# A mixture-of-experts tail on one core: routing and weight pieces spread over tile steps, and eight read-back buffers finished by VectorE

## The chip, the cores and the metric

One Trainium2 chip, one of its NeuronCores. The metric is the device time of one execution in microseconds (us).

## The reference

Eight batches of 512 tokens with 256 features pass through one transformer block:

```
mod = silu(c) @ wmod                         # 8 x (6 x 256): shifts, scales and gates, per batch
h = layernorm(x) * (1 + ca) + sa
x = x + ga * attention(h)                    # 16 heads of 128, 4 key/value heads, rope, causal
h = layernorm(x) * (1 + cb) + sb
probs = softmax(h @ gate_w.T)                # 15 experts, the best 2 of each token
y = sum over the 2 choices of prob_e * (silu(h @ w1[e].T) * (h @ w3[e].T)) @ w2[e].T
z = the same with the shared expert, without a probability
x = x + gb * (y + z)
```

The inner width of an expert is 176. The gates `ga` and `gb` are kept at least 0.25 from zero.

## The kernel before

Every product is made in three float16 passes: an operand is split in a high part (ScalarE casts it) and a low part (VectorE or GpSimd subtracts the high part from the original), and `split_product` adds high x high, high x low and low x high in PSUM. So each weight and each activation has a `_hi` and a `_lo` tile.

A first phase loops over the 8 batches: project, attend 16 heads, and, one batch behind, project out, normalise a second time, route the tokens and scatter them with an indirect DMA into a table in memory (`hd`, "expert_in") that has a region for each expert, with its rows in the order of arrival. The 16th region belongs to the shared expert and takes all 4096 tokens in order. The routing of a batch is a chain over TensorE and VectorE with ScalarE's exponentials in it: logits, choice, marks (one-hot), counts by a product with a triangular matrix, destination rows; then GpSimd scatters.

A second phase, which the change is about, runs over tiles of 128 rows: 32 of the shared expert (`NSH`), then 80 routed ones (`NRT`). A routed tile's expert and start row come from a table that VectorE computes from the final counts (24 steps, `table_step`). `run_tiles` calls for each step g from -3 a function `ahead(g)` and then `tile_step`; each engine has its own version of both. A step works on four tiles at once (`stages`): `t1` transposes tile g+3, `up` makes the up-projection of tile g+2, `t2` transposes the activations of tile g+1, `dn` makes the down-projection of tile g. TensorE's order in a step is t1, up, t2, dn. ScalarE copies the high parts and takes the SiLU, VectorE makes the low parts, the gating and the result in `ys`. A shared result is multiplied by the gate `gb` (`gates`) and added to `xs` by GpSimd (`shared_add`); `ys` has 8 slots, so VectorE waits for the add of eight tiles before. A routed result is scaled by its probability and sent by GpSimd with an indirect DMA to `results` (`yd`).

The experts' weights come in eight pieces (`P2`): 0 to 3 of w1 and w3 (1.4 MB each), 4 to 7 of w2 (0.7 MB each). A piece is loaded into one of three staging buffers (`STAGE_OF`), its high part is made by ScalarE (`weights_hi`), its low part by VectorE (`weights_lo`, and `own_lo` for the shared expert's 256 columns) and by GpSimd (`down_lo`). A staging buffer is loaded again when the low part of its last piece is done. The order of each queue is written out by hand. ScalarE makes piece 0 and 1 between heads, then

```
for n in (2, 4, 3, 5): weights_hi(n)       # after the last head
if g == -3: weights_hi(6)                  # ahead(-3), ahead of the first tile's copy
if g == 0: rows_hi(2 * B - 1, 0 and 1); weights_hi(7)
```

The last batch's routing is done in `ahead`: TensorE's logits in step 2 and counts in step 6; VectorE's destinations in step 6, the table in steps 7 and 9. The first up-projection waits for the low parts of pieces 0 to 3. GpSimd's queue: low parts 4, the inverse deviation (`inverse_std`), 5, 6, 7, five shared adds, eight scatters of the last batch with four adds, sixteen pad rows (`zrow` behind each region) with eight adds, `end_scatter`, the other fifteen adds. SyncE loads the first routed tile when the pads have landed (`pads_stored`) and the scatter has ended (`batch_sent`). VectorE waits with the result of the first routed tiles for all 32 adds.

The end: when all results are sent, SyncE reads them back batch by batch, both choices, 0.5 MB each, into four buffers `yk`; the fifth batch waits until the first has been used. GpSimd adds the two choices, VectorE multiplies by the gate and adds `xs` into one of two buffers `yo`, and ScalarE's queue stores it.

Of the kernel before, what the change touches and what calls it, by code (L numbers as in the profile page):

```python
# [7 lines left out]
def adaln_moe_kernel(nc, x, c_t, wmod, wqkv_t, wo_t, gate_t, w13_t, w2_t, rope, tabc, tokc, out):  # L8
# [25 lines left out]
    B, S, D = x.shape  # L34
# [34 lines left out]
    with ctx:  # L69
# [3 lines left out]
        def sem(name):  # L73
# [107 lines left out]
        yk = sb("yk", [128, 4, 2, TT, D], fp32, p3)  # L181
        yo = sb("yo", [128, 2, TT, D], fp32, p3)
# [82 lines left out]
        gates_loaded = sem("gates_loaded")  # L265
# [5 lines left out]
        results_loaded = [sem(f"results_loaded{r}") for r in range(4)]  # L271
        choices_added, sum_gated = sem("choices_added"), sem("sum_gated")
        output_ready = sem("output_ready")
        output_stored = [sem("output_stored0"), sem("output_stored1")]
# [65 lines left out]
        def rows_bank(n, m):  # L340

            return m if n == 0 else 6 + m if n == 2 * B - 1 else 7 - m
# [19 lines left out]

        def pst1(m):
# [15 lines left out]
        def _(sp):  # L379
# [56 lines left out]
            def stage_piece(n):  # L436
                hi, lo, p, w = P2[n]
                if n < 2 * KK:
                    src = w13_t[n // 2, :, (n % 2) * w:(n % 2 + 1) * w]
# [13 lines left out]
            for n in (2, 3, 5, 6):  # L453
                sp.wait_ge(piece_lo_set, {2: 1, 3: 2, 5: 3, 6: 4}[n])
                if n == 5:
                    sp.wait_ge(head_projected, B * NH)
                    sp.wait_ge(shared_rows_stored, 16 * B)
                    for r in range(UNR):
                        load_shared(r)
                stage_piece(n)  # L460
            sp.dma_start(gates[:, :, :], mscr[:, 5 * D:6 * D].unsqueeze(0).to_broadcast([128, B, D])).then_inc(gates_loaded, 16)
# [26 lines left out]
            for b in range(B):  # L488
                if b >= 4:
                    sp.wait_ge(output_ready, b - 3)  # L490
                for k in range(2):
                    sp.dma_start(yk[:, b % 4, k, :, :], by_choice[:, k, b * TT:(b + 1) * TT, :]).then_inc(results_loaded[b % 4], 16)

        @block.gpsimd
        def _(pool):
# [135 lines left out]
            def down_lo(n):  # L631
# [3 lines left out]
                pool.wait_ge(piece_hi_set, n - 2 * KK + 1)  # L635
                pool.wait_ge(head_projected, B * NH)
# [1036 lines left out]
```

## Time and profile before

| | |
|---|---|
| median of 3 runs | 1449.62 us (1449.25 to 1450.09) |
| the profiled execution | 1449.13 us |
| its span, first to last instruction | 1447.5 us |
| granted TensorE clock, mean of the span | 0.959 |
| busy: TensorE, VectorE | 1293.9 us (89%), 1268.1 us (88%) |
| busy: GpSimd, ScalarE | 902.2 us (62%), 807.2 us (56%) |

Each time in the rows is in microseconds from the span's start unless a unit stands there. PE is TensorE's matmul, DVE VectorE, ACT ScalarE, POOL GpSimd, SP SyncE; a name as `xs L644` is the tile that is written and the line in the kernel. A clock of 1.00 is TensorE's full speed, 0.50 the lower of its two levels.

### The profile page before, as it was taken

The numbers are of one execution on the slowest core, as the hardware profiler recorded it, in microseconds if no ns is written. First come the engines' busy times: TensorE is split into PE (matmuls) and PEld (weight loads), VectorE is DVE, ScalarE is ACT, GpSimd is POOL, SyncE is SP. The second block draws the span as 40 slices with busy tenths as digits, with TensorE's granted clock in tenths as the row PEclk, the third lists the DMA queues.
The fourth block names the chain that finished last, engine by engine and source line by source line (L and its number), as shares of the span: only waits on it lengthen the run. The fifth ranks groups of instructions, "written<-read, shape, count | busy, mean of one in ns | idle before, by whom it ended". The sixth has DMA issues, their size and how long they took to land. (4 is left out here: it accounts for less than half of the span.)

```text
span 1447.5 us, 29331 instructions
## 1 busy us (share of the span) xinstructions
PE 1293.9 (89%) x9791; PEld 908.8 (63%) x9791; DVE 1268.1 (88%) x2874; ACT 807.2 (56%) x2213; POOL 902.2 (62%) x1108
## 2 busy tenths in 40 slices
PE   2869999999999999999999999999998469999950
PEld 0337766766676677667666766776666348888840
DVE  5989889999989989999999999898986567999967
ACT  3248637843882596378438825963794544444420
POOL 0465458657856774786578557747864555556555
PEclk7899999999999999999999999999999789999985
DMA  6350131123104210411231043004132624344437
GB/s 244 102 145 17 30 81 38 34 71 94 47 1 107 70 35 20 116 42 34 60 103 45 5 101 76 27 16 118 45 122 73 189 63 123 104 126 129 127 120 255
DMA packets 78654, 121.30 MB, mean 84 GB/s; under 512 B 11711, under 2 KB 49730, under 8 KB 77388
## 3 DMA queue, kind: packets, MB, share of 16 engines
q1 hardware_dynamic: 66604, 96.18, 24.4%
q0 software_dynamic: 7680, 19.06, 3.9%
q10 hardware_dynamic: 4224, 4.19, 0.8%
q8 instruction: 82, 1.34, 0.4%
q14 instruction: 64, 0.52, 0.1%
HBM read 49.96 MB, written 29.57 MB: 55 GB/s over the span
## 5 line engine op out<-in xcount | busy, mean ns | idle before, releaser
L563 POOL TENSOR_TENSOR pr<-pr,rinv 128x512 f32<-128x512 f32 (+3 forms) x512 | 361.8, 737 | 155.0 <-DVE rinv L982 154.4
L553 POOL TENSOR_TENSOR rot<-rot,rt 128x512 f32<-128x512 f32 x160 | 208.8, 1310 | 206.3 <-DMA rt<-rot 205.2
L725 ACT ACTIVATE pr<-ps,negm 128x512 f32<-128x512 f32 (+3 forms) x512 | 266.0, 536 | 96.5 <-DVE negm L977 96.0
L977 DVE TENSOR_REDUCE negm<-ps 128x1 f32<-128x512 f32 (+3 forms) x512 | 221.8, 479 | 22.9 <-PE ps L1420 22.0
L711 ACT CAST qk_hi<-rot 128x512 f16<-128x512 f32 x160 | 99.2, 620 | 237.8 <-POOL rot L553 237.6
L988 DVE SCALAR_TENSOR_TENSOR pt_lo<-ps,pt_hi 128x512 f16<-128x512 f32 (+1 forms) x384 | 215.6, 590 | 4.1 <-ACT pt_hi L733 4.1
L959 DVE TENSOR_TENSOR rot<-ps,ropes 128x1024 f32<-128x1024 f32 x160 | 194.6, 1221 | 23.7 <-PE ps L1337 16.7
L733 ACT ACTIVATE pt_hi<-ps 128x512 f16<-128x512 f32 (+1 forms) x384 | 188.0, 533 | 19.0 <-PE ps L1439 14.8
L1439 PE MATMUL ps<-ident,pr 128*128 128x128 f32 x1280 | 171.2, 277 | 16.9 <-DVE pt_lo L988 14.9
L1439 PEld LDWEIGHTS ps<-ident,pr 128*128 128x128 f32 x1280 | 139.9, 142 | 33.1 <-DVE pt_lo L988 16.5
L1335 PE MATMUL ps<-qk_hi 128*128 128x512 f16 (+3 forms) x512 | 153.7, 300 | 7.2 <-ACT pr L725 7.2
L1335 PE MATMUL ps<-pt_hi,v_hi 128*128 128x512 f16 (+3 forms) x512 | 154.5, 302 | 4.7 <-DVE lg L1089 4.1
L1336 PE MATMUL ps<-pt_lo,v_hi 128*128 128x512 f16 (+3 forms) x512 | 154.5, 302 | 0.0
L964 DVE TENSOR_TENSOR qk_lo<-rot,qk_hi 128x512 f16<-128x512 f32 x160 | 151.7, 948 | 2.7 <-ACT qk_hi L711 2.7
L1336 PE MATMUL ps<-qk_lo,qk_hi 128*128 128x512 f16 (+3 forms) x512 | 153.3, 299 | 0.0
L1337 PE MATMUL ps<-qk_hi,qk_lo 128*128 128x512 f16 (+3 forms) x512 | 153.2, 299 | 0.0
L1337 PE MATMUL ps<-pt_hi,v_lo 128*128 128x512 f16 (+3 forms) x512 | 148.0, 302 | 0.0
L1336 PE MATMUL ps<-wo_lo,qk_hi 128*128 128x256 f16 x512 | 139.6, 273 | 0.0
L1335 PE MATMUL ps<-wo_hi,qk_hi 128*128 128x256 f16 x512 | 139.6, 273 | 0.0
L1337 PE MATMUL ps<-wo_hi,qk_lo 128*128 128x256 f16 x512 | 139.6, 273 | 0.0
L1335 PE MATMUL ps<-hT_hi,wqkv_hi 128*128 128x512 f16 x320 | 123.3, 385 | 12.2 <-DVE rot L959 10.7
L1336 PE MATMUL ps<-hT_lo,wqkv_hi 128*128 128x512 f16 x320 | 123.0, 384 | 0.0
(206 smaller groups left out, 3060.5 us busy)
## 6 DMA issues: line engine op xcount, KB each, us to landing
rt<-rot SPq DMA_DIRECT2D x320, 128.0 KB, 2.4
xt<-expert_in SPq DMA_DIRECT2D x80, 130.0 KB, 2.1
yk<-results SPq DMA_DIRECT2D x16, 512.0 KB, 6.6
stage<-w_t SPq DMA_DIRECT2D x4, 1408.0 KB
expert_in<-hm_b SPq DMA_DIRECT2D x8, 512.0 KB, 6.1
xt<-expert_in SPq DMA_DIRECT2D x32, 128.0 KB, 2.3
out<-yo ACTq DMA_DIRECT2D x8, 512.0 KB, 5.0
rows_b<-mod_rows SPq DMA_DIRECT2D x8, 384.0 KB, 3.8
```

What stands on the lines that cost most here:

```text
L553: nc.gpsimd.tensor_tensor(rt1[:, r, :], rt1[:, r, :], rt2[:, r, :], ALU.subtract).then_inc(qk_rotated, 1)
L563: last = nc.gpsimd.tensor_tensor(p, p, rinv[:, slot, i:i + 1].to_broadcast([128, w]), ALU.mult)
L725: nc.scalar.activation(pr[:, slot, P_AT[i]:P_AT[i] + w], ps[:, bank, col:col + w], ACT.Exp, bias=negm[:, slot, i:i + 1], accum_out=rsum[:, ...
L733: nc.scalar.activation(pt_hi[:, h % 2, at:at + w], ps[:, bank, 0:w], ACT.Copy, scale=PSCALE).then_inc(probs_t_hi, 1)
L959: nc.vector.tensor_tensor(rot[:, r, :, :], ps[:, chunk_bank(n), :].unsqueeze(1).to_broadcast([128, 2, S]), ropes[:, :, :], ALU.mult).then_ ...
L964: nc.vector.tensor_tensor(qk_lo[:, n, :], rt1[:, n % RSLOTS, :], qk_hi[:, n, :], ALU.subtract).then_inc(qk_lo_set, 1)
L977: nc.vector.tensor_reduce(negm[:, slot, i:i + 1], ps[:, bank, col:col + 128 * (i + 1)], AX.X, ALU.max, negate=True).then_inc(max_ready, 1)
L988: nc.vector.scalar_tensor_tensor(pt_lo[:, h % 2, at:at + w], ps[:, bank, 0:w], PSCALE, pt_hi[:, h % 2, at:at + w], ALU.mult, ALU.subtract) ...
L1335: nc.tensor.matmul(dst, a_hi, b_hi, start=first, stop=False, skip_group_check=True)
L1336: nc.tensor.matmul(dst, a_hi, b_lo, start=False, stop=False, skip_group_check=True)
L1337: return nc.tensor.matmul(dst, a_lo, b_hi, start=False, stop=last, skip_group_check=True)
L1439: last = nc.tensor.transpose(ps[:, bank, col + (i - j) * 128:col + (i - j + 1) * 128], pr[:, h % GRP, at:at + 128], ident[:, :])
```

## The change

- **Order of the pieces.** Pieces 0 and 1 are now the halves of w1 and w3 that hold the shared expert, and only they are waited for ahead of the first shared tile. ScalarE makes 4, 2, 5 after the last head; pieces 6, 3 and 7 come during the shared tiles in four parts each (`PARTS`), ScalarE in steps 9 to 12, 14 to 17 and 20 to 23, VectorE's low parts of piece 3 in steps 24 to 27.
- **The last batch's routing in steps.** One modulated tile ahead of each of the steps -3 to 0, row transposes in steps 0 and 3, logits in 6, exponentials in 8, choice in 9, weights in 10, marks in 11 to 13, counts in 14, destinations in 15 and 16, the table in 17 to 23. The PSUM bank for it is bank 5; so the transposes of the activations (`pst2`) have bank 4 alone, and TensorE waits for the low part of the tile before.
- **Gates.** They are loaded in two parts among the first tile loads, and are waited for at the results of tiles 0 and 8.
- **GpSimd's queue.** Low parts 4 and 5, the inverse deviation, ten shared adds, low part 6, the scatters with four adds, the pads with eight, `end_scatter`, low part 7, the last ten adds.
- **The end.** `yk` has eight buffers, so no load waits. VectorE adds the choices, multiplies by the gate and adds `xs`, all in place; ScalarE's queue stores from `yk`.

```diff
-        yk = sb("yk", [128, 4, 2, TT, D], fp32, p3)
-        yo = sb("yo", [128, 2, TT, D], fp32, p3)
+        yk = sb("yk", [128, B, 2, TT, D], fp32, p3)
...
-              for k in range(KK) for h in range(2)]
+              for h in (1, 0) for k in range(KK)]
-        STAGE_OF = [0, 1, 0, 1, 2, 0, 1, 2]
-        STAGED = [16, 16, 32, 32, 16, 48, 48, 32]
+        STAGE_OF = [0, 1, 0, 1, 2, 1, 2, 2]
+        STAGED = [16, 16, 32, 48, 16, 32, 32, 48]
+        PARTS = 4
...
         def pst2(m):
-            return ps[0:HI, 4 + m % 2, 0:2 * 128].rearrange("p (k t) -> p k t", k=2)
+            return ps[0:HI, 4, 0:2 * 128].rearrange("p (k t) -> p k t", k=2)
...
+            sp.wait_ge(piece_lo_set, 1)
+            stage_piece(2)
+            sp.wait_ge(piece_lo_set, 2)
+            stage_piece(5)
+            sp.wait_ge(head_projected, B * NH)
+            sp.wait_ge(shared_rows_stored, 16 * B)
+            for r in range(UNR):
+                load_shared(r)
+                if r in (2, UNR - 1):
+                    of = slice(0, 2) if r == 2 else slice(2, B)
+                    sp.dma_start(gates[:, of, :], mscr[of, 5 * D:6 * D].unsqueeze(0).to_broadcast(
+                        [128, 2 if r == 2 else B - 2, D])).then_inc(gates_loaded[r // 4], 16)
             sp.wait_ge(down_lo_set, 1)
             sp.wait_ge(own_lo_set, 1)
-            stage_piece(7)
+            stage_piece(6)
...
+                if n == 12:
+                    sp.wait_ge(down_lo_set, 2)
+                    sp.wait_ge(own_lo_set, 2)
+                    stage_piece(3)
+                if n == 24:
+                    sp.wait_ge(down_lo_set, 3)
+                    stage_piece(7)
...
             for b in range(B):
-                if b >= 4:
-                    sp.wait_ge(output_ready, b - 3)
                 for k in range(2):
-                    sp.dma_start(yk[:, b % 4, k, :, :], by_choice[:, k, b * TT:(b + 1) * TT, :]).then_inc(results_loaded[b % 4], 16)
+                    sp.dma_start(yk[:, b, k, :, :], by_choice[:, k, b * TT:(b + 1) * TT, :]).then_inc(results_loaded[b], 16)
...
             down_lo(4)
+            down_lo(5)
             inverse_std(2 * B - 1)
-            for n in range(5, len(P2)):
-                down_lo(n)
-            for n in range(5):
+            for n in range(10):
                 shared_add(n)
+            down_lo(6)
             begin_scatter(B - 1)
             for j in range(2 * TT):
                 scatter(j)
                 if j % 2:
-                    shared_add(5 + j // 2)
+                    shared_add(10 + j // 2)
...
             end_scatter(B - 1)
-            for n in range(5 + TT + NE // 2, NSH):
+            down_lo(7)
+            for n in range(10 + TT + NE // 2, NSH):
                 shared_add(n)
...
-            for n in (2, 4, 3, 5):
+            for n in (4, 2, 5):
                 weights_hi(n)
...
-                if g == 3:
+                if g in (1, 4):
+                    rows_hi(2 * B - 1, g // 4)
+                if g == 8:
                     router_exps(B - 1)
+                if 9 <= g < 9 + PARTS:
+                    weights_hi_part(6, g - 9)
+                if 14 <= g < 14 + PARTS:
+                    weights_hi_part(3, g - 14)
+                if 20 <= g < 20 + PARTS:
+                    weights_hi_part(7, g - 20)
...
             for b in range(B):
+                total = yk[:, b, 0, :, :]
+                dve.wait_ge(results_loaded[b], 32)
+                nc.vector.tensor_tensor(total, total, yk[:, b, 1, :, :], ALU.add).then_inc(choices_added, 1)
                 dve.wait_ge(choices_added, b + 1)
-                total = yk[:, b % 4, 0, :, :]
                 nc.vector.tensor_tensor(total, total, gates[:, b:b + 1, :].to_broadcast([128, TT, D]),
                                         ALU.mult).then_inc(sum_gated, 1)
                 dve.wait_ge(sum_gated, b + 1)
-                if b >= 2:
-                    dve.wait_ge(output_stored[b % 2], 16 * (b // 2))
-                nc.vector.tensor_tensor(yo[:, b % 2, :, :], total, xs[:, b * TT:(b + 1) * TT, :],
-                                        ALU.add).then_inc(output_ready, 1)
+                nc.vector.tensor_tensor(total, total, xs[:, b * TT:(b + 1) * TT, :], ALU.add).then_inc(output_ready, 1)
```

## Rows read from the trace of the kernel before

**Rows 1.** The head of the page.
```profile
span 1447.5 us, 29331 instructions
```

**Rows 2.** The chain that ended last, 1130 to 1151 us: start, us, what.
```profile
1130.54 0.33 SPq L446
...
1134.67 11.35 DMA stage<-w_t
...
1150.67 0.47 PE ps L1335
```

**Rows 3.** Timeline of TensorE: start, us, engine, line, operation, in brackets idle before.
```profile
1154.76 1.04 PE L1354 MATMUL ps<-ident,hm_b 128*128 128x128 f32 x8
...
1187.68 0.48 PE L1335 MATMUL ps<-w_hi,xT_hi 128*128 128x352 f16 x1 [5.13 <-DVE xT_lo L1278]
...
1210.44 0.38 PE L1596 MATMUL ps<-ident,small 128*88 128x128 f32 x2
...
1212.43 0.38 PE L1596 MATMUL ps<-ident,small 128*88 128x128 f32 x2
...
1235.20 0.39 PE L1575 MATMUL ps<-ident,xt 128*128 128x128 f32 x2
```

**Rows 4.** Busy time by windows: PE, PEld, DVE, ACT, POOL, clock, DMA share, GB/s.
```profile
1150.00:1156.00 6.00, 5.33 (x28) 3.68 (x29) 2.21 (x6) 3.59 (x9) 4.03 (x1) 0.63 0.54 161
1174.00:1178.00 4.00, 3.49 (x29) 2.45 (x29) 3.93 (x29) 0.68 (x2) 0.72 (x1) 0.62 0.13 33
1193.50:1237.00 43.50, 43.38 (x349) 35.31 (x350) 31.72 (x91) 20.61 (x65) 23.89 (x38) 1.00 0.38 111
1240.00:1280.00 40.00, 40.00 (x324) 32.56 (x322) 37.57 (x142) 19.16 (x60) 23.49 (x40) 1.00 0.41 122
```

**Rows 5.** VectorE: timeline, and line 1127 over the span (ns min/median/max).
```profile
1172.52 0.76 DVE L1099 TENSOR_TENSOR prob<-ex,lsum 128x60 f32<-128x60 f32 x1
...
1211.26 0.42 DVE L1298 TENSOR_TENSOR aT_lo<-ps,aT_hi 88x256 f16<-88x256 f32 x1
...
L1127 DVE TENSOR_SCALAR hot<-rep x8: 222/294/816, 295.9 to 1176.7; 128x120 f32<-128x120 f32 x8
```

**Rows 6.** Busy time by windows, at the end (columns as in rows 4).
```profile
1406.00:1408.00 2.00, 0.00 (x0) 0.00 (x0) 0.00 (x0) 0.00 (x0) 2.00 (x1) 0.50 1.09 386
```

**Rows 7.** Timeline of the end.
```profile
1398.53 1.00 POOL L677 DMA_INDIRECT results<-ys,goal  x1 [0.16 <-issue]
...
1405.95 2.33 POOL L685 TENSOR_TENSOR yk<-yk 128x1024 f32<-128x1024 f32 x1 [6.42 <-DMA yk<-results]
...
1409.57 3.25 DVE L1328 TENSOR_TENSOR yo<-yk,xs 128x1024 f32<-128x1024 f32 x1
...
1443.00 1.23 DVE L1328 TENSOR_TENSOR yo<-yk,xs 128x1024 f32<-128x1024 f32 x1
```

**Rows 8.** Timeline of VectorE at the start of the tiles.
```profile
1131.72 1.22 DVE L1002 SCALAR_TENSOR_TENSOR xn<-ps,rows_b 128x1024 f32<-128x1024 f32 x1
1132.86 3.17 DVE L1179 TENSOR_TENSOR w_lo<-rt,w_hi 88x256 f16<-88x256 f32 x1
```

**Rows 9.** Timelines of ScalarE and GpSimd, 1107 to 1200 us.
```profile
1122.40 1.90 ACT L798 ACTIVATE rt<-rt 88x2048 f32<-88x2048 f32 x1
...
1166.91 1.28 ACT L751 ACT_TABLE_LOAD   x1
...
1132.17 3.57 POOL L637 TENSOR_TENSOR w_lo<-rt,w_hi 88x1792 f16<-88x1792 f32 x1
...
1139.49 1.10 POOL L521 TENSOR_TENSOR rstd<-vare,cst 128x4 f32<-128x4 f32 x1
```

**Rows 10.** Timeline of GpSimd, and DMA issues (KB each, median us to landing).
```profile
1179.95 0.19 POOL L376 TENSOR_TENSOR carry<-ident 128x1 f32<-128x1 f32 x1 [3.78 <-DVE idxs L1155]
...
1196.17 0.72 POOL L644 TENSOR_TENSOR xs<-xs,ys 128x256 f32<-128x256 f32 x1 [1.04 <-DVE ys L1305]
...
1213.44 0.54 POOL L665 DMA_DIRECT2D expert_in<-small  x1 [0.91 <-issue]
...
expert_in<-small POOLq DMA_DIRECT2D x16, 130.0 KB, 2.5
```

More of the change, by code:

```diff
@@ L264, in adaln_moe_kernel @@
         result_evacuated = sem("result_evacuated")
-        gates_loaded = sem("gates_loaded")
+        gates_loaded = [sem(f"gates_loaded{k}") for k in range(2)]
         shared_added = sem("shared_added")
@@ L361, in run_tiles, with route_bank @@
                 tile_step(g // UNR, g % UNR)
+        def route_bank(b):
+            return (LG_BANK, R_BANK) if b < B - 1 else (5, 5)
         def pst1(m):
@@ L680, in _ @@
                         oob_is_err=False).then_inc(result_sent[r], 16)
-            for b in range(B):
-                pool.wait_ge(results_loaded[b % 4], 32 * (b // 4 + 1))
-                nc.gpsimd.tensor_tensor(yk[:, b % 4, 0, :, :], yk[:, b % 4, 0, :, :], yk[:, b % 4, 1, :, :],
-                                        ALU.add).then_inc(choices_added, 1)
         @block.scalar
@@ L839, in _ @@
                 act.wait_ge(output_ready, b + 1)
[L840 to L842 removed]
+                act.dma_start(od[:, b * TT:(b + 1) * TT, :], yk[:, b, 0, :, :]).then_inc(output_stored, 16)
+            act.wait_ge(output_stored, 16 * B)
         @block.vector
@@ L896, in modulate_last @@
                 dve.wait_ge(batch_sent, b + 1)
-                for i in range(TT):
-                    dve.wait_ge(xn_set, b * TT + i + 1)
-                    nc.vector.scalar_tensor_tensor(hm_b[:, i, 0:D], xn[:, i, :], rstd[:, i:i + 1], rows_b[:, 1, :],
-                                                   ALU.mult, ALU.add).then_inc(ln2_done, 1)
+                dve.wait_ge(xn_set, b * TT + i + 1)
+                nc.vector.scalar_tensor_tensor(hm_b[:, i, 0:D], xn[:, i, :], rstd[:, i:i + 1], rows_b[:, 1, :],
+                                               ALU.mult, ALU.add).then_inc(ln2_done, 1)
             dve.wait_ge(x0_loaded, 16)
@@ L1190, in _ @@
             statistics(2 * B - 1, (B - 1) * TT)
-            modulate_last(B - 1)
-            own_lo(5)
             step = [0]
@@ L1207, in _, with table_counts @@
             cnt, tiles, cum, off, base = (tcnt[:, k, :] for k in range(5))
-            def table_columns():
+            hot0, hot1 = thot[:, 0, :], thot[:, 1, :]
+            col = [tcol[:, k:k + 1] for k in range(6)]
+            def table_counts():
                 then(nc.vector.tensor_copy(runu[:, 0:E], run[0:1, :]))
@@ L1247, in table_rows @@
                 assert step[0] == TABSTEPS
             def ahead(g):
-                if g == 0:
-                    for m in range(2):
-                        rows_lo(2 * B - 1, m)
-                    dve.wait_ge(gates_loaded, 16)
-                if g == 2:
+                if -3 <= g < -3 + TT:
+                    modulate_last(B - 1, g + 3)
+                if g in (2, 5):
+                    rows_lo(2 * B - 1, g // 3)
+                if g == 7:
                     router_logits(B - 1)
-                if g == 4:
+                if g == 9:
@@ L1526, in count @@
                 for j in range(TT):
-                    last = nc.tensor.matmul(ps[:, R_BANK, at:at + E], ones[:, :], hot16[:, j, :],
+                    last = nc.tensor.matmul(ps[:, route_bank(b)[1], at:at + E], ones[:, :], hot16[:, j, :],
                                             start=(j == 0), stop=(j == TT - 1), skip_group_check=True)
@@ L1594, in tile_step @@
                         pe.wait_ge(act_ready, n + 1)
+                        if n > 0:
+                            pe.wait_ge(act_t_lo, n)
                         for k in range(2):
-                            last = nc.tensor.transpose(ps[0:HI, 4 + m % 2, k * 128:(k + 1) * 128],
+                            last = nc.tensor.transpose(ps[0:HI, 4, k * 128:(k + 1) * 128],
                                                        hh[:, m % 2, k * HI:(k + 1) * HI], ident[:, :])
```

151 lines of the change are left out of this document (84 added, 67 removed).

## The prediction, made before the result was known

> **What bounds the kernel now.** The page comes first: one core, a span of 1447.5 us [rows 1]. The profiled execution took 1449.13 us, so 1.6 us lie around the span, and the median of the three runs shown, 1449.62, is 0.5 above it. The sum below is made on the span. The change touches nothing ahead of the last head's attention (about 1110 us), so the next views are the busy time by windows and the chain of waits from there on. They show four stretches.
>
> First, a hole. When the last head's output is projected, SyncE loads the first tiles (1130.54), yet their first up-projection starts at 1150.67. The chain runs through a weight piece, 11.35 us from issue to landing [rows 2]. The tiles are there long before, but ScalarE stands in its queue at the pieces, ahead of the tile's copy.
>
> Second, the shared tiles. One step of TensorE (transpose, up, transpose, down) takes 1.99 us when nothing holds it: two transposes of activations start at 1210.44 and 1212.43 [rows 3]. From the first up-projection to there TensorE is far from full: its clock is 0.63 and 0.62 in two windows, where from 1193.5 it is 1.00 and TensorE busy in 43.38 of 43.5 us [rows 4]. Routing and table work on VectorE stand in the way in lumps: behind the table's columns TensorE idles 5.13 us. The first routed tile is transposed at 1235.20 [rows 3].
>
> Third, the routed tiles, 80 at 1.99 us, TensorE busy in all 40 of 40 us at full clock and VectorE in 37.57 [rows 4]. That part is not changed, except that the transposes of the activations share one bank. The new wait asks for VectorE's low part of the tile before; the down-projection right behind it asks for the same now. The transposes of 1210.44 have their low part at 1211.26 to 1211.68 [rows 5], 0.75 us before the next ones at 1212.43, so I cost it at nothing; with VectorE more than 0.75 us later it would cost the excess in each step.
>
> Fourth, the end: from the last result scatter at 1398.53 [rows 7] to 1447.5, 49 us, all DMA, GpSimd adds and VectorE. Where DMA runs it moves 386 GB/s [rows 6]; 16 loads and 8 stores of 0.524 MB, 12.58 MB, are 32.6 us of pure transfer, and the rest is gaps. GpSimd's add and VectorE's two operations are slower beside each other: 3.25 us against 1.23 us for the same add [rows 7].
>
> **Step 1, the start of the tiles.** Before, the residual, 1.2 us, starts at 1131.72 behind piece 3's low part [rows 8]. In the changed order (pieces 4, 2, 5 ahead of the tiles, piece 3 in quarters later) ScalarE does piece 4 at 1110, right after the last head (2 x 1.9 us [rows 9]), piece 2 from about 1120 as now (its scaling of piece 4 follows at 1122.40), piece 5 to 1126.3, and is free when the first tile comes. VectorE then starts the residual at 1130.5, when TensorE's last projection ends, 1.2 us earlier. Next is the add of x. GpSimd's low half of piece 4 takes 3.57 us and held back VectorE's subtraction of 256 columns: it began 0.7 us behind GpSimd, ended 0.3 us behind it and is shown with 3.17 us [rows 8, 9]; here it holds the add instead. GpSimd: piece 4 to 1134.7, VectorE's add to 1135.9, piece 5 to 1139.5 (new ahead of the inverse deviation), inverse deviation 1.4 us to 1140.9. VectorE: statistics 2 us in between, one modulated tile, the first low part: the first up-projection starts at 1141.9. That is 8.7 us earlier. Bounds: 1139.5 if GpSimd gets by without collisions, 1144 if VectorE loses both turns.
>
> The Trainium skill, "SBUF — State Buffer", section "Who interferes with whom", says that a VectorE instruction with two SBUF inputs and a GpSimd one that reads SBUF exclude one another for a whole instruction, while one with a PSUM input does not contend. The 3.17 us agree. By that rule step 13's marks (below) wait for all that is left of GpSimd's 4.06 us, where their own row shows at most 0.6 us of waiting beside shorter instructions; the sum would be 1.7 us lower by that row alone.
>
> **Step 2, from there to the scatter of the last batch.** Everything of the last batch's routing is now spread over steps 0 to 16. From the first up-projection to step 0 I take 4.5 us (4.1 today from 1150.67 to the row transposes at 1154.76 [rows 2, 3], a modulated tile more): 1146.4. Then 16 steps at 1.99, 31.8; extra TensorE work of transposes, logits and counts, 2.0; the rest of the low clock, 1.0. ScalarE's exponentials sit in step 8 with two table loads of 1.28 us [rows 9], an estimate of 3.8 us in all, where ScalarE has 20.61 of 43.5 us busy [rows 4], so 1.0 us free a step; with the choice right behind it (some ten instructions of VectorE, an estimate of 1.5 us, the longest 0.76 [rows 5]) TensorE loses 3.2, and 1.0 more for a fall of the clock as at 1174 [rows 4]. Down piece 6 (4.06 us at GpSimd, by width from 3.57) comes free at step 12 and is under way when VectorE wants the one-hot marks of step 13: that instruction takes 0.22 us alone and up to 0.82 beside GpSimd's short ones [rows 5]; held like the subtraction above it waits till the end of piece 6, 2.3 (bounds 0.6 and 4). The destinations are written 1.2 us into step 16. Sum: 1146.4+31.8+2.0+1.0+3.2+1.0+2.3+1.2 = 1188.9. Today GpSimd begins this scatter at 1179.95 [rows 10]: **it gets 9 us later**, although the tiles start earlier, since it moved from step 6 to step 16. Bounds: 1182 with no stall, 1194 with twice the stalls.
>
> **Step 3, what is queued behind that.** GpSimd's order is fixed: eight scatters, sixteen pad rows, a shared add after every second. From 1179.95 the last pad is issued at 1213.44, 33.5 us later, 1.0 of it spent waiting for a result [rows 10], which is long there in the new order. SyncE may load the first routed tile only once all pads have landed, 2.5 us [rows 10], and I take the same for the load, which has their size. So the first routed tile is there at 1188.9 + 32.5 + 2.5 + 2.5 = 1226.4, and 1.1 more for SyncE's registers and for VectorE's quarters of piece 3 that hold GpSimd: 1227.5. The tiles themselves would be there at about 1187.7 + 13 x 1.99 + 5 of VectorE's table lumps (the 5.13 us of idle time and its rows, now in lumps of 0.7 to 1.8 us a step) = 1218.6. So TensorE waits some 9 us at the first routed tile for GpSimd's chain; today the pads are in 19 us ahead. Against 1235.20 the gain is 7.7.
>
> TensorE restarts cold: after the hole it ran at 0.63 for six us [rows 4], 0.37 x 6 = 2.2 us lost. I take 2.2. Shared adds 22 to 31 and piece 7 stand behind the pads; piece 7 is done at 1226 and ten adds of 0.72 at 1233 [rows 10], the result of tile 32 comes at about 1234: no further cost, 2 us if they are late. Net of steps 1 to 3: -5.5.
>
> **Step 4, the end.** The loads have eight buffers and no wait; GpSimd is out, so VectorE does 24 operations of 1.22 us [rows 7], 29.3 us, from the first landing at 1405.95 at best: 1435.3, and the last store takes 3.3 (end of the last add 1444.2 to the span's end 1447.5): 1438.6. The transfers: outputs leave at 0.52 MB per 3.7 us, 143 GB/s, so loads get about 243 of 386; the last pair lands at about 1432.4, its three operations end at 1436.8, its store at 1440.0. I take 1440.0: **-7.5**. Bounds: -8.9 by VectorE, -3.5 if the stores lag behind the queued loads and each step loses another 0.5 us.
>
> The Trainium skill, "DMA: Bandwidth & Descriptors", section "Queues, rings and completion order", says that a DMA engine goes round the queues that have work, packet by packet. No row of before has a deep queue of loads beside stores. By that rule the stores get their share; were all loads served first, they would be in by 1424 and VectorE's 1438.6 would decide.
>
> Sum: -5.5 - 7.5 = -13.0; span 1434.5, the execution 1436.1, the median 1436.6.
>
> **The rivals.**
> A, GpSimd's chain does not bind, because the routing gets to step 16 with hardly a stall (1182, its first tile at 1220.5, the tiles about there too). Then the gain of steps 1 to 3 is 14.7 and no cold start, with the end 22: 1427.4. For it: routing operations are mostly 0.2 us. Against it: ScalarE's table loads in one step.
> B, the end gives nothing: DMA runs without a gap for stretches today, and VectorE takes over 8 adds. For B the 24 operations would have to take 1.5 us each beside DMA, 36.5 us in sum, ending at 1446. Against: the last add takes 1.23 [rows 7], though beside few transfers. Gain 5.5 to 7: 1443.4.
> C, the tiles start late anyway: piece 5, 0.7 MB behind piece 2, lands after 1130, or the tile loads wait behind it. Then the start is at about 1148, the scatter at 1195, the first routed tile at 1233.6: gain 1.6 less 2.2 for the clock, 7.5 from the end: 1442.7.
> D, slower: GpSimd's chain again, but decisive. The end's 7.5 is eaten when the first routed tile comes at 1240.5 or later (5.3 late plus 2.2 clock), that is when the scatter begins at 1202, so when a step costs 2.8 us rather than 2 over the 16. Every step now carries routing work on two engines and a quarter of a weight piece; at 3.0 us a step the time is 1452. Against: VectorE is busy in 31.72 of 43.5 us of the shared tiles [rows 4], so it has about 0.5 us free in a step of 1.99, and most added lumps are below 1.1 us.
> E, the change has no effect at the end and start because both stay DMA-bound: at 386 GB/s a 1.4 MB piece takes 3.7 us [rows 6], and nothing else asks for DMA then, so I give it little: 1449.6.
>
> **How the numbers follow.** The forecast (within 4 us of 1436.6) has 0.55, A 0.14, B 0.10, C 0.10, D 0.07, E 0.04. The range goes from A's side, 1428, to B and C, 1444; the bounds of step 2 (-7, +5) and of step 4 (-1.4, +4) combined span about the same. A measurement here tells 0.2% (2.9 us) from no change. Faster: the forecast, A, B, C, 0.89; same 0.04; slower 0.07.
>
> **What would show it.** First up-projection near 1142; GpSimd's last-batch scatter starting near 1189, later than today; a hole of some 9 us in TensorE just ahead of the first routed tile, near 1227.5, and a clock below 1.00 behind it; VectorE alone in the end, 24 operations of 1.2 us, loads in one unbroken stretch, 41 us from the last scatter to the last store. The forecast is wrong if there is no hole (A), if the end's operations are longer than 1.3 us (B), or if the scatter begins after 1200 (D).

## The result, and where the time went

The changed kernel takes 1427.25 us (median of 4 runs, 1426.8 to 1427.75), the kernel before 1449.43 on the same chip (1447.4 to 1450.09). The ratio is 0.9847, with a 95% interval of 0.9831 to 0.9863. The forecast was 1436.6 with a range down to 1428. The direction was right, the size was not: 22 us came, 13 were forecast, and the result lies 0.75 us below the range (1428 to 1444).

The head of the page after:

```profile
span 1426.1 us, 29465 instructions
```

The profiled execution took 1427.75 us. The next table cuts both spans at the same events. "Origin" is the start of VectorE's low part of weight piece 0, ahead of everything that the change touches.

| event, us | before | after | difference of the stretch | forecast |
|---|---|---|---|---|
| origin | 1111.14 | 1109.11 | -2.03 | 0 |
| first up-projection | 1150.67 | 1140.30 | -8.34 | -8.7 |
| first transpose of the first routed tile | 1233.20 | 1216.57 | -6.26 | +1.0 |
| last result scatter | 1398.53 | 1385.64 | +3.74 | +2.2 |
| end of the span | 1447.5 | 1426.1 | -8.51 | -7.5 |

The first row is not the change's. In the other profiled runs below the origin lies between 1108.8 and 1112.0, with no pattern. These 2.0 us are a part of the 8.4 between the span that was forecast (1434.5) and the one measured, and they alone are more than the distance to the range; on a second chip the same two kernels differ by 20.7 us (changed_again below). The start and the end came within 1 us of the forecast. What was missed is above all the stretch between the first up-projection and the first routed tile, by 7.3 us.

One thing in it is a slip of reading. The prediction took 1235.20 [rows 3] for the transpose of the first routed tile, and it is that of the second. The first is one step of 2.0 us earlier, at 1233.20. With the right row the same working would have forecast 2.0 us less gain, so the slip hid part of the miss, which was 9.3 us.

**The start.** The chain that ended last, after; start, us, what. It answers to [rows 2].

```profile
1130.05 8.06 POOL w_lo L650 x2
...
1138.34 1.05 POOL rstd L534
...
1139.82 0.43 DVE xT_lo L1330
1140.30 0.48 PE ps L1390
```

ScalarE's queue and the weight piece's DMA are gone from this chain. In their place GpSimd does both low halves, 8.06 us, before the inverse deviation for which the first tile waits. How much that is worth depends on the landing that is gone: 11.35 us in the trace of before, and 14.34 in that of tail_only below, whose tiles start in the old order. There the first up-projection is 3.0 us later (42.50 us from the origin, not 39.53), so the start gives 8.3 us by the one trace and 11.3 by the other.

**The shared tiles.** TensorE's waits from 1135 to 1260, after; the columns are the waiting group, the releaser, us in total, times, longest.

```profile
PE ps L1390 <- DVE xT_lo L1330: 12.8, 6, 8.7
PE ps L1631 <- DMA xt<-expert_in: 2.1, 1, 2.1
PE ps L1578 <- DVE hot L1149: 1.3, 1, 1.3
```

The 8.7 is the wait ahead of the first tile. The hole at the first routed tile is there, with its releaser as forecast (the tile's load), but it is 2.1 us long and not 9. GpSimd's timeline after answers to [rows 10]; in brackets the idle time before and its releaser:

```profile
1174.66 4.06 POOL L650 TENSOR_TENSOR w_lo<-rt,w_hi 88x2048 f16<-88x2048 f32 x1 [3.27 <-ACT w_hi L830]
1184.64 0.19 POOL L380 TENSOR_TENSOR carry<-ident 128x1 f32<-128x1 f32 x1 [5.92 <-DVE idxs L1175]
1184.99 1.04 POOL L582 DMA_INDIRECT expert_in<-hm_b,idxs  x1 [0.16 <-issue]
...
1197.28 0.73 POOL L657 TENSOR_TENSOR xs<-xs,ys 128x256 f32<-128x256 f32 x1
1197.95 1.18 POOL L678 DMA_DIRECT2D expert_in<-small  x2
1199.14 0.74 POOL L657 TENSOR_TENSOR xs<-xs,ys 128x256 f32<-128x256 f32 x1
1199.82 1.09 POOL L678 DMA_DIRECT2D expert_in<-small  x2
...
1212.82 4.05 POOL L650 TENSOR_TENSOR w_lo<-rt,w_hi 88x2048 f16<-88x2048 f32 x1
1216.84 4.81 POOL L657 TENSOR_TENSOR xs<-xs,ys 128x256 f32<-128x256 f32 x7
```

The scatter begins later than before, as step 2 said, though by 4.7 us and not 9: at 1184.64, counted as step 2 counted it (before 1179.95), its first DMA instruction 0.35 us behind, at 1184.99 (1180.31). What no step said is the speed of the pads. They run two at a time without a gap, and a pair with its add takes 1.78 us (1.87 for the first pair, 1197.95 to 1199.82). The last pad is issued at 1211.16, 26.5 us after 1184.64, where step 3 had 32.5.

**From the first routed tile on.** VectorE's timeline, after:

```profile
1176.13 2.67 DVE L1147 TENSOR_SCALAR hot<-rep 128x120 f32<-128x120 f32 x1
...
1217.45 0.42 DVE L1330 TENSOR_TENSOR xT_lo<-ps,xT_hi 128x256 f16<-128x256 f32 x1 [2.47 <-ACT xT_hi L849]
1217.80 3.19 DVE L1335 TENSOR_TENSOR second<-xt,rowno 128x1 f32<-128x1 f32 x1
...
1222.97 0.56 DVE L1335 TENSOR_TENSOR second<-xt,rowno 128x1 f32<-128x1 f32 x1
```

The comparison of 128x1 takes 3.19 us for the first routed tile, beside GpSimd's seven queued adds, and 0.56 for the second. Busy time by windows, after (columns as in [rows 4]):

```profile
1174.00:1178.00 4.00, 3.64 (x30) 2.73 (x27) 3.94 (x14) 2.97 (x8) 3.34 (x1) 1.00 0.14 37
1215.00:1220.00 5.00, 3.01 (x12) 1.80 (x13) 2.55 (x2) 0.85 (x3) 5.00 (x6) 0.72 0.45 111
1220.00:1225.00 5.00, 4.53 (x34) 3.23 (x32) 4.93 (x14) 1.91 (x7) 2.54 (x5) 0.93 0.41 108
1240.00:1280.00 40.00, 40.00 (x324) 32.66 (x322) 37.43 (x142) 19.29 (x61) 23.82 (x41) 1.00 0.44 128
1390.00:1420.00 30.00, 0.00 (x0) 0.00 (x0) 26.19 (x22) 0.00 (x0) 0.00 (x0) 0.50 1.08 383
```

The clock falls to 0.72 behind the hole; of its two levels, 1.2 and 2.4 GHz, TensorE spent some of that window at the lower. The steady part (1240 to 1280) has the same 324 matmuls in 40 us as before [rows 4], so there the shared bank for the activations' transposes costs nothing.

**The end.** Timeline after, answering to [rows 7], and the DMA issues (KB each, median us to landing):

```profile
1385.64 1.00 POOL L691 DMA_INDIRECT results<-ys,goal  x1 [0.16 <-issue]
...
1393.02 1.23 DVE L1379 TENSOR_TENSOR yk<-yk 128x1024 f32<-128x1024 f32 x1 [8.45 <-DMA yk<-results]
1394.28 1.22 DVE L1381 TENSOR_TENSOR yk<-yk,gates 128x1024 f32<-128x1024 f32 x1
1395.54 1.22 DVE L1384 TENSOR_TENSOR yk<-yk,xs 128x1024 f32<-128x1024 f32 x1
...
1419.08 1.23 DVE L1379 TENSOR_TENSOR yk<-yk 128x1024 f32<-128x1024 f32 x1 [0.32 <-DMA yk<-results]
...
1421.60 1.23 DVE L1384 TENSOR_TENSOR yk<-yk,xs 128x1024 f32<-128x1024 f32 x1
```

```profile
yk<-results SPq DMA_DIRECT2D x16, 512.0 KB, 9.0
out<-yk ACTq DMA_DIRECT2D x8, 512.0 KB, 7.0
```

VectorE alone does the 24 operations at 1.22 us, with one wait of 0.32 behind the first. The transfers run at 383 GB/s without a gap. Last result scatter to the end: 40.5 us, before 49.0.

### The profile page after: what moved, and what is told of

It reads as the page before. It is cut to its first block and busy times, and to the rows that moved or that the text cites. A ratio compares the mean times of both kernels' runs of the same rounds, so it can differ in the third digit from the quotient of the medians.

```text
span 1426.1 us, 29465 instructions
## 1 busy us (share of the span) xinstructions
PE 1290.3 (90%) x9791; PEld 905.7 (64%) x9791; DVE 1267.7 (89%) x2885; ACT 808.7 (57%) x2228; POOL 879.9 (62%) x1100
## 3 DMA queue, kind: packets, MB, share of 16 engines
q8 instruction: 83, 1.36, 0.4%
```

## The experiments

The table has every kernel that ran beside the two. "Ratio" is to the kernel before on the same chip, with its 95% interval. The five columns behind it are us from the origin to the first up-projection, the scatter's first instruction, the last pad and the first routed tile, and then from that tile to the last result scatter; the last is from there to the end.

| kernel | us | ratio | up | scatter | last pad | routed tile | routed part | end |
|---|---|---|---|---|---|---|---|---|
| before | 1449.43 | 1 | 39.53 | 69.17 | 102.30 | 122.06 | 165.33 | 48.97 |
| after | 1427.25 | 0.9847 (0.9831, 0.9863) | 31.19 | 75.88 | 102.05 | 107.46 | 169.07 | 40.46 |
| tail_only | 1442.15 | 0.9942 (0.9925, 0.9959) | 42.50 | 71.73 | 105.16 | 124.63 | 165.33 | 40.34 |
| tail_undone | 1436.99 | 0.9912 (0.9896, 0.9928) | 30.98 | 75.55 | 101.15* | 107.40 | 168.36 | 48.40 |
| pads_held | 1433.95 | 0.9896 (0.9879, 0.9914) | 31.03 | 75.09 | 108.17 | 113.74 | 168.80 | 40.39 |
| table_lump | 1434.17 | 0.9889 (0.9871, 0.9908) | 31.18 | 75.04 | 100.34* | 115.13 | 165.67 | 40.35 |
| changed_again | 1428.61 | 0.9859 (0.9844, 0.9874) | 31.18 | 75.81 | 101.47* | 107.84 | 168.66 | 40.39 |
| low7_vector | 1427.08 | 0.9847 (0.9833, 0.9861) | 30.16 | 74.67 | 100.31* | 106.38 | 168.32 | 40.41 |
| inv_first | 1428.98 | 0.9867 (0.9852, 0.9882) | 30.97 | 74.94 | 100.54* | 106.54 | 169.03 | 40.46 |
| low5_later | 1425.13 | 0.9839 (0.9826, 0.9853) | 28.16 | 72.06 | 97.66* | 103.78 | 168.50 | 40.45 |
| adds_early | 1427.62 | 0.9847 (0.9833, 0.9862) | 30.73 | 77.86 | 100.18* | 110.39 | 166.14 | 40.32 |
| adds_early_low5 | 1426.21 | 0.9837 (0.9820, 0.9854) | 27.66 | 74.47 | 96.82* | 107.21 | 165.98 | 40.37 |
| all_three | 1422.34 | 0.9812 (0.9798, 0.9826) | 28.70 | 76.40 | 98.72* | 104.96 | 167.50 | 40.46 |

(*) The start of the last pair, whose second pad is 0.55 later. tail_only to table_lump shared one chip, changed_again to low5_later a second, the last three a third; the changed kernel itself is not among the runs of the first and the third. changed_again is the changed kernel itself, and its two ratios, 0.9847 and 0.9859, are both used below for the comparison with it. Each interval is about 0.15% (2 us) to either side, so a difference of two ratios below 3 us is not clear of the noise.

The columns come from one execution each. tail_only repeats the old order of the tiles, and its first routed tile lies 2.6 us from that of before.

### The end alone, and all but the end

tail_only is the kernel before with the change's last part only; tail_undone is the changed kernel without it.

```diff
-                if b >= 4:
-                    sp.wait_ge(output_ready, b - 3)
...
-                nc.gpsimd.tensor_tensor(yk[:, b % 4, 0, :, :], yk[:, b % 4, 0, :, :], yk[:, b % 4, 1, :, :],
...
+                nc.vector.tensor_tensor(total, total, yk[:, b, 1, :, :], ALU.add).then_inc(choices_added, 1)
...
+                nc.vector.tensor_tensor(total, total, xs[:, b * TT:(b + 1) * TT, :], ALU.add).then_inc(output_ready, 1)
```

> The kernel before with the changed end alone (eight buffers, VectorE adds, gates and adds x in place). Theory (the end is worth what the two profiles show between the last result scatter and the last store, 49.0 against 40.5 us, and nothing else depends on it): 8.5 us faster than before, 1441, the first routed tile as late as before. Rival (part of the 22 us measured between before and after is the start of the program, which moved by 2 us between the two profiles, or the end gains only with the earlier tiles): less than 6 us.

> The changed kernel with the old end (four buffers, GpSimd adds, two output buffers). Theory (the tile part is worth the rest, independent of the end): 8.5 us slower than the changed kernel, near 1436; the first routed tile at 1216 to 1219 as in the changed kernel. Rival (the two parts overlap): 5 us or less, or more than 11.

The end alone gives 1 - 0.9942 = 0.58%, 8.4 us. Its stretch is 40.34 us against 48.97, and put back into the changed kernel it is 48.40 again. GpSimd's eight adds take 24.4 us there, 3.07 each, where VectorE's take 1.22. So the end is worth 7.9 to 8.6 us in both surroundings; the ratios say 8.4 alone, and 7.7 to 9.4 us (0.9912 against 0.9859 and 0.9847) on top of the rest. Which part of it gives how much, the eight buffers or VectorE in GpSimd's place, no run separates: in the old end VectorE also waits up to 4.10 us for a store from one of the two `yo` to be done (trace of before, 1431.66).

### The pads held back

pads_held keeps the order and makes GpSimd's sequencer wait, once, until the adds ahead of the pads are done.

```diff
             pool.wait_ge(table_step, 2)
             pool.wait_ge(zero_rows_set, 4)
+            pool.wait_ge(shared_added, UNR + 10 + TT)
             for e in range(0, NE):
                 at = pool.value_load(runu[0:1, bass.ds(e, 1)], min_val=0, max_val=PAD0)
```

> The changed kernel with one wait more in GpSimd's queue, ahead of the sixteen pad rows: for its own add that stands behind the last scatter, so that its sequencer can't fetch the pads' addresses while the scatters still run. Theory (the pads took 1.78 us a pair in the changed kernel and 2.45 before because the sequencer had run ahead of the engine through the address loads): a pair is back at about 2.4 us, the last pad 5 us later, the hole ahead of the first routed tile 7 us instead of 2, the time 5 to 7 us longer. Rival (the pads are faster for another reason, fewer transfers beside them or a freer port): pairs stay at 1.8 us, the time within 1 us of the changed kernel.

GpSimd's timeline of pads_held:

```profile
1198.52 0.62 POOL L679 DMA_DIRECT2D expert_in<-small  x1 [1.63 <-issue]
1199.67 0.57 POOL L679 DMA_DIRECT2D expert_in<-small  x1 [0.54 <-issue]
1200.25 0.74 POOL L657 TENSOR_TENSOR xs<-xs,ys 128x256 f32<-128x256 f32 x1
1200.99 0.56 POOL L679 DMA_DIRECT2D expert_in<-small  x1
```

The pads are single again with the gaps of 0.54 to 0.59 us in which the engine waits for its sequencer. A pair takes 2.41 us (2.47 the first) rather than 1.78. The last pad is 6.1 us later, the first routed tile 6.3, and the ratio rises by 0.004 to 0.005, 5 to 7 us. That shows both halves of the point. The chain of pads sets the first routed tile, us for us. And the sequencer's start decides how long the chain is. In the trace after, the sequencer already works on the pads while the engine still scatters (the chain that ended last; POOLq is the sequencer, L677 the pads' value load, which reads the address):

```profile
1186.56 0.55 POOLq L677
...
1211.16 2.23 DMA expert_in<-small
...
1214.44 2.08 DMA xt<-expert_in
```

The sixteen value loads in before, after and pads_held, with the start of the first and the last, and what GpSimd waited for ahead of the pads in before and pads_held (1179 to 1219; us, times, longest; the trace after has no such wait):

```profile
L664 POOLq TENSOR_LOAD <-runu x16: 286/319/526, 1191.9 to 1212.0; - x16
L677 POOLq TENSOR_LOAD <-runu x16: 284/294/790, 1186.3 to 1206.4; - x16
L678 POOLq TENSOR_LOAD <-runu x16: 288/338/493, 1197.0 to 1215.4; - x16
```

```profile
POOL expert_in L665 <- issue: 6.0, 10, 0.9
POOL expert_in L679 <- issue: 6.6, 9, 1.6
```

The sequencer's own work on the pads is about as long in all three, 18 to 20 us from the first load to the last, 1.2 to 1.3 us a pad. Only its start differs: 11.6 us behind the scatter's first instruction before, 1.3 us in the changed kernel, 13.1 in pads_held. Level with the engine, the sequencer sets the pace, and the last pad follows the last value load by 1.5 us. With the lead, half of the loads are done before the engine reaches the first pad at 1197.95, and the engine's own 1.78 us a pair set the pace.

What held it before is seen on VectorE:

```profile
1191.37 0.42 DVE L1305 SCALAR_TENSOR_TENSOR ys<-ps,gates 128x256 f32<-128x256 f32 x1 [0.46 <-PE ps L1337]
```

This is the result of the ninth tile, for which the last add among the scatters waits, and the first value load follows at 1191.9. The engine was still scattering, so this wait shows no idle time. The visible wait of 1.04 us [rows 10] comes behind it, when the lead is already gone. In the new order the tiles are some ten steps further when the scatter begins: its adds find their results ready, and the sequencer goes on to the pads as soon as VectorE has written the table's first values (`runu`, 1186.15).

### The table's work in one lump

```diff
-                if g == 19:
                     table_bases()
-                if g == 20:
                     table_experts()
-                if g == 21:
                     table_starts()
```

> The changed kernel with the table's columns not spread: all four parts behind the counts in step 18. Theory (a lump above VectorE's slack stops TensorE for the excess; GpSimd's chain is ahead of the first routed tile by 2 us): TensorE idles some 3 to 4 us more in step 18 and less in steps 19 to 21, the tiles reach step 29 about 1 to 2 us later, inside the 2.1 us hole: the time within 1.5 us of the changed kernel. Rival (spreading the lumps is what made the change): 4 us slower or more.

The expectation missed. The kernel is 4 to 6 us slower than the changed one (by 0.9859 and 0.9847), and that is the rival's number. Timelines of TensorE, VectorE and GpSimd in table_lump:

```profile
1196.85 0.47 PE L1387 MATMUL ps<-w_hi,xT_hi 128*128 128x352 f16 x1 [5.54 <-DVE xT_lo L1327]
...
1221.13 0.47 PE L1387 MATMUL ps<-w_hi,xT_hi 128*128 128x352 f16 x1 [5.38 <-DVE xT_lo L1327]
```

```profile
1214.35 6.38 DVE L1214 SCALAR_TENSOR_TENSOR w_lo<-stage,w_hi 128x704 f16<-128x704 f32 x1
```

```profile
1213.89 4.05 POOL L650 TENSOR_TENSOR w_lo<-rt,w_hi 88x2048 f16<-88x2048 f32 x1
1217.91 3.40 POOL L657 TENSOR_TENSOR xs<-xs,ys 128x256 f32<-128x256 f32 x4
```

The lump costs TensorE 5.54 us at once and the clock (0.50 from 1195 to 1200). GpSimd's chain is not longer: its last pad comes no later than in the changed kernel. But the tiles' steps are late, so the third and fourth quarter of weight piece 3 are still to do when GpSimd begins piece 7, and the third lasts 6.38 us rather than 0.88 (the same quarter at 1209.20 of the trace after). TensorE no longer waits for the tile's load: the hole has changed its cause. Spreading the table is thus worth 4 to 6 us and not at most 1.5.

### What holds VectorE at the first routed tile, and at the start

Three edits to the changed kernel. low7_vector gives GpSimd's piece 7 to VectorE in quarters; inv_first and low5_later move GpSimd's piece 5.

```diff
-            down_lo(7)
...
+                if 28 <= g < 28 + PARTS:
+                    down_lo_part(7, g - 28)
```

```diff
-            down_lo(5)
             inverse_std(2 * B - 1)
+            down_lo(5)
```

```diff
-            down_lo(5)
             inverse_std(2 * B - 1)
             for n in range(10):
                 shared_add(n)
+                if n == 0:
+                    down_lo(5)
```

> The changed kernel, unedited, beside the next three on one chip: the number that they are compared with. Every theory expects 22 us less than before.

> The changed kernel with the low part of piece 7 made by VectorE in four parts in steps 28 to 31 (an estimate of 0.55 us each) instead of by GpSimd (4.05 us) between the pads and the last shared adds. Theory (from the first routed tile to the last scatter the changed kernel takes 169.1 us where before took 165.3, because VectorE's first comparison of a routed tile has two SBUF inputs and is held 3.1 us by GpSimd's piece 7 and the row of seven adds behind it): GpSimd's adds are through before that comparison, it takes under 1 us, and the time is 2 to 3 us shorter. Rival (the 3.7 us are TensorE's low clock after the hole alone): no change, or 1 us slower for the work added to VectorE.

> The changed kernel with GpSimd's inverse deviation ahead of the low part of piece 5. Theory (the first up-projection waits for GpSimd's two low parts and the inverse deviation; but piece 5's low part, 3.6 us, then starts at once and holds VectorE's modulated tile, which has two SBUF inputs): the inverse deviation is ready 3.7 us earlier, the first modulated tile is held by about as much, the first up-projection within 1 us of the changed kernel's 1140.3 and the time within 1 us. Rival (no exclusion, only GpSimd's queue counts): first up-projection 3.5 us earlier and the time 3 us shorter.

> The changed kernel with the low part of piece 5 moved behind the first shared add, so that neither GpSimd's queue nor its port stands before the modulated tiles. Theory: the first up-projection 3.5 us earlier (about 1137), and, since the scatter of the last batch is counted in steps from there, the pads, the first routed tile and the end 3 to 3.5 us earlier. Rival (GpSimd's chain or the loads absorb it): the first up-projection is earlier, the time the same.

low7_vector: the first comparison is down to 0.34 us, but the stall sits in VectorE's first quarter of piece 7, beside GpSimd's queued adds. VectorE's and GpSimd's timelines in it:

```profile
1213.38 3.53 DVE L1221 TENSOR_TENSOR w_lo<-rt,w_hi 88x512 f16<-88x512 f32 x1
```

```profile
1212.91 4.57 POOL L657 TENSOR_TENSOR xs<-xs,ys 128x256 f32<-128x256 f32 x6
```

The routed part is 168.3 us against 168.7, and the time is 1.5 us lower, which is within the noise; theory's 2 to 3 were not reached.

inv_first: the inverse deviation comes 3.5 us earlier, counted from the origin (25.7 against 29.2), and the tile only 0.2. Its shifted rows need a VectorE instruction of 0.48 us, which now meets piece 5:

```profile
1136.85 3.80 DVE L919 SCALAR_TENSOR_TENSOR hm_b<-xn,rstd,rows_b 128x256 f32<-128x256 f32 x1 [1.22 <-POOL rstd L534]
```

```profile
1136.81 3.56 POOL L650 TENSOR_TENSOR w_lo<-stage,w_hi 88x1792 f16<-88x1792 f32 x1
```

low5_later moves piece 5 behind the first tile's own adds. The tiles start 3.0 us sooner, the scatter 3.75, the first routed tile 4.1, the last result 4.2, and the time is 3.5 us lower (1428.61 to 1425.13), not far above the noise but in line with the stages. What the start gives passes through the whole chain to the end.

### GpSimd's adds ahead of the scatter, and all three together

```diff
+            for n in range(10, 10 + TT):
+                shared_add(n)
             begin_scatter(B - 1)
             for j in range(2 * TT):
                 scatter(j)
-                if j % 2:
-                    shared_add(10 + j // 2)
```

adds_early_low5 has low5_later's edit too, all_three also low7_vector's.

> The changed kernel, with shared adds 10 to 13 moved from between the scatter instructions of the last batch to ahead of them, where GpSimd stands idle for 5.9 us waiting for the destinations. Theory, GpSimd's chain still sets the first routed tile: the scatter begins as before (75.8 us after VectorE's low part of piece 0), the last pad comes 2.9 us sooner (98.6), the hole of 2.1 us ahead of the first routed tile is gone since TensorE reaches it at about 105.3, and the time is 2 to 3 us below the changed kernel's (ratio to the kernel before 0.984, the changed kernel's being 0.986). Rival, the hole is only where a wait shows that VectorE's late comparison (held 3 us by piece 7 and the adds) would make anyway: the hole goes, the first routed tile comes at 105.3, but the last result scatter stays within 1 us of 276.5 and the ratio at 0.986.

> As the one above, and GpSimd's low half of piece 5 moved behind the inverse deviation and its first shared add, so that the tiles start 3 us sooner. Theory, two costs that add: the tiles start at 28.2, the scatter at 72.1, the last pad at 94.8, the first routed tile at 101.5 to 102.5, and the time is 5 to 6 us below the changed kernel's, ratio 0.982. Rival, with both, the routed tiles start before GpSimd's adds and piece 7 are through, so the loss behind the first routed tile grows: last result scatter no sooner than with the later piece 5 alone (272.3), ratio 0.984.

> As the one above, and the low half of piece 7 done by VectorE in quarters in steps 28 to 31, not by GpSimd in one piece of 4.05 us. Theory, GpSimd's piece 7 and the adds behind it hold VectorE's first routed comparison for 3 us, so without it the stretch from the first routed tile to the last result scatter falls from 168.7 towards the 165.3 of the kernel before, and the time is 1 to 3 us below the version above, ratio 0.980 to 0.981. Rival, as when this was done alone: the adds that are queued hold one of the quarters for as long, the stretch stays at 168.3, and the ratio is within 0.001 of the version above.

adds_early gained nothing clear of the noise, and neither theory had the reason. The four adds were not free in GpSimd's idle time. They ran at 1179.66 beside the last of VectorE's marks, two of which took 0.7 us instead of 0.2, and the scatter began 2 us later; the two marks account for 1.0 of it. The pads were still 1.3 us sooner, and piece 7 with them, so that it met VectorE's last quarter of piece 3:

```profile
1213.11 4.33 DVE L1214 SCALAR_TENSOR_TENSOR w_lo<-stage,w_hi 128x704 f16<-128x704 f32 x1
```

The hole (now 3.34 us, released by VectorE) came before the first routed tile, and the routed part was 2.5 us shorter than in changed_again: the same loss, booked elsewhere. With the later piece 5 the picture is the same (0.9837, against 0.9839 for that alone). With piece 7 off GpSimd as well, all_three has no wait of TensorE above 1.9 us from 1170 to 1250, a clock of 1.00 from 1212 to 1230 (0.91 in the trace after), and a ratio of 0.9812. That is the lowest of the table, 5 to 7 us below the changed kernel.

It does not show that the three edits need each other. Alone they gave 3.5 us, 1.5 and 0 to 1.7, which add up to 5 to 6.7, as much as the three together. Nor does the trace of all_three show where its gain over the later piece 5 comes from. Its execution was the slowest of the five (1425.36 us, the others 1421.76 to 1422.64), and in it the last result scatter is 272.5 us from the origin, where low5_later has 272.3. The low clock and the long hold of the comparison are gone, yet its routed part is 167.5 us, 2.2 above before's.

## Why the prediction was wrong, step by step

**Step 1, right in its chain and, with some luck, in its size.** 8.34 us against 8.7, by GpSimd's two low halves, 8.06 us, ahead of the inverse deviation. The collisions fell otherwise: VectorE's add of x, which was to be held, came first and took 1.23 us (1129.74), GpSimd's piece 4 behind it took 4.38 instead of 3.57, and the first scaling of VectorE was held in its place (1.71 us at 1132.97, 0.48 for the next). And the 8.34 are counted from a single trace of the old order; by tail_only's they would be 11.3.

**Step 2, right in kind, 2.7 us too long.** From the first up-projection to the scatter 44.3 us against 47.0. The marks of step 13 were held by piece 6 as said: 2.67 us for an instruction of some 0.2, against 2.3 us of waiting. The Trainium skill, "SBUF — State Buffer", section "Who interferes with whom", gives VectorE and GpSimd one shared pair of ports, which a VectorE copy or scalar operation in a two-port mode, or one with two SBUF inputs, can want; whoever comes second waits for the other's whole instruction. Here the trace agrees: the marks ended at 1178.80 and piece 6 at 1178.72. They have one input from SBUF, so it is the first of the two cases and not the one of two inputs that the prediction told. The fall of the clock that was taken from the window at 1174 did not come (1.00 there, against 0.62 [rows 4]).

**Step 3, the step that failed.** "1188.9 + 32.5 + 2.5 + 2.5" took the length of GpSimd's chain from the trace of before, less its one visible wait for a result of 1.0 us. It is 26.5 us. The 32.5 still held the 6.0 us in ten gaps in which the engine waited for its sequencer, one of them in [rows 10] (0.91 at 1213.44), and they are gone where the sequencer has its lead: the chain is 6.0 us shorter. pads_held takes the lead away and gives the last pad back its 6.1 us, and TensorE's hole is 8.2 us long in it, near the 9 that were forecast. The sum of the miss: 6.0 here, 2.7 of step 2 and 0.7 between the last pad and the tile (5.4 us, not 6.1) are 9.3; less the 2.0 of the slip they are the 7.3 of the first table.

**The cost behind the hole, too small.** 2.2 us were taken for the clock, and 3.74 came. "Piece 7 is done at 1226 and ten adds at 1233: no further cost" asked only whether the results are late. The adds' other effect was overlooked: one VectorE instruction of 128x1 lasts 3.19 us beside them. How the 3.74 divide between this and the clock is not shown; with the low clock and the long hold gone, all_three still has 2.2 of them.

**Step 4, right in its order, 1 us too small.** The last pair of loads was there 33.4 us after the last result scatter (forecast 33.9), VectorE done after 37.2 (38.3), the last store after 40.5 (41.5). The Trainium skill, "DMA: Bandwidth & Descriptors", section "Queues, rings and completion order", lets the engines go round the queues that have work. The trace agrees: with all 16 loads queued, the stores still land in 7.0 us, and the last loads are in at 1419, not 25 us after the scatter as they would be if served first.

**The rivals.** A gave the number, 1427.4, and was not what happened. Its mechanism was a scatter at 1182 with hardly a stall and no hole. The scatter began at 1184.99 and the hole is there; the pads were faster. That its number came is luck. What A had right is that the end and the start pass through with little lost between. B, C and E fall with the table's rows: the end gives 8.5 us, the tiles start at 1140.3. D's place was right: a chain 6 us longer costs 6 us, as pads_held shows.

What stays open: the 2.0 us ahead of the origin, the parts of the 3.74 us behind the first routed tile, the parts of the end's gain, and where all_three gains. The pads' chain itself is no longer open: the 1.6 us ahead of the first pad in pads_held and the gaps behind it are both rounds of the sequencer, from the released wait or the last pad to the next. A run in which the value loads are done early in the old order was not made.

## What to carry to other kernels

A chain read from a trace has the pace of its queue as it stood there: where the engine idles in it for its own sequencer, ask since when the sequencer could have been at work had no semaphore held it (also one that cost the engine nothing), and price the chain both ways: at the sequencer's pace and at the engine's. Price also what a queue of short GpSimd instructions does to VectorE, not only whether their results are in time. A stall that moves when one edit is made has more than one cause; and before several edits together are called more than their sum, add up what each gave alone.

## What the runs showed of the hardware

- A pad (address load from SBUF and a DMA issued by GpSimd) costs 0.54 to 0.56 us of engine time, and GpSimd's sequencer works on it for some 1.2 us (16 value loads started within 18.4 us in pads_held). With the sequencer level with the engine there is a gap of 0.54 to 0.59 us; with the sequencer ahead it is gone, and a pair with an add of 0.74 takes 1.78 us rather than 2.41.
- Small VectorE instructions can be held as long as large ones: one of 128x1 took 3.19 us beside seven adds of GpSimd's (2.61 in changed_again), one of 128x120 with one input from SBUF 2.67 us beside a piece of 4.06. Beside a piece and adds of GpSimd's together a quarter of a piece took 6.38 us (table_lump).
- Queued adds of 0.7 us held a VectorE instruction over several of them (3.53 us in low7_vector): it did not get in after the first add. In adds_early, where a quarter of a piece waited beside piece 7, it did get in between the piece and the adds (4.33 us, ended 0.75 behind the piece, and the first add took 1.36).
- The same load of 1.4 MB took 11.35 us from issue to landing in one execution of the old order and 14.34 in another (before, tail_only).
